# Attention scores in two transformer layers: one 72-row matmul per tile, or three 32-row matmuls in four row groups

### What does this kernel compute?

```python
# layer 0: 512 fixed keys, no mask
score = jnp.einsum('bhsd,bhtd->bhst', qh, kh) / jnp.sqrt(jnp.float32(DH))   # DH = 8
attn = jax.nn.softmax(score, axis=-1)
a = jnp.einsum('bhst,bhtd->bhsd', attn, vh)
# layer 1: keys from x itself, 1024 of them, causal; q and k are layer-normed
scores = jnp.einsum('bshd,bthd->bhst', q / jnp.sqrt(Hd).astype(q.dtype), k)
scores = jnp.where(future[None, None, :, :], jnp.finfo(scores.dtype).min, scores)
attn = jax.nn.softmax(scores, axis=-1)
ctx = jnp.einsum('bhst,bthd->bshd', attn, v)
```

### What was edited?

Each head gets a row group of 32 partitions: partition 4 f + r of a group of four heads holds feature f, with key part r for r < 3, and r = 3 for the row of the maximum. `KT` holds the keys so; `QT[:, x]` holds query part x, three times over. A score is now three matmuls (x = 0, 1, 2) of 32 rows that add up in PSUM. One step X of the plan does two heads for the exponentials and two heads of the other parity for the maxima; its twelve matmuls go x by x, so that four in a row are in four row groups. Two maxima are one reduction over two banks; the ring has two such pairs instead of four banks. The value matmuls are issued in two halves of the columns, three pairs later; there are 12 exponential tiles instead of 8. The stacks are built by DMAs from SBUF to SBUF; the scratch tensors in DRAM are gone. In the second attention the first two diagonal blocks share one tile.

```diff
-NSLOT = 8
-AHEAD_L0, AHEAD_L1 = 8, 20
+NSLOT = 12
+AHEAD_L0, AHEAD_L1 = 4, 5
-SHIFT_LEAD = 6
+SHIFT_LEAD = 3
+LATE = 3
...
+    diag = [(((0, 0, P), (1, P, 2 * P)), c, True), (((2, 0, 3 * P),), c, True), (((3, 0, 4 * P),), c, True)]
+    if c == 0:
+        return diag
+    return [full[0], diag[0], full[1], diag[1], full[2], diag[2], full[3]]
...
-        QSA = sb("QSA", [P, B * NH * S], BF16)
-        KSB = sb("KSB", [P, 2 * NH * S], BF16)
+        QT = sb("QT", [P, 3, NCH, NH // 4, CH], BF16)
+        KT = sb("KT", [P, NCH, NH // 4, CH], BF16)
...
+                def stack(u):
+
+                    c, g = u // 4, u % 4
+                    feats = slice(32 * g, 32 * g + 32)
+                    sp.wait_ge(sm(f"parts{a}"), (a + 1) * c + 1)
+                    for r in range(3):
+                        load(QT[r::4, :, c, g, :], PARTS[feats, c % 2, 0], f"rows{g}")
                     if a == 0:
                         return
-                    sp.wait_ge(sm("parts1"), 2 * c + 1)
-                    unstack_q(scrQ1[c], PARTS[0], f"scr1_{2 * c}")
                     sp.wait_ge(sm("parts1"), 2 * c + 2)
-                    unstack_k(scrK1[c], PARTS[1], f"scr1_{2 * c + 1}")
...
+                    for r in range(3):
+                        load(KT[r::4, c, g, :], PARTS[feats, c % 2, 1, r, :], f"rows{g}")
...
-                def ring_bank():
-                    if m >= 4:
-                        ring_freed(m - 3)
-                    return bank(m % 4)
+                def ring_slot():
+                    if m >= 2:
+                        ring_freed(m - 1)
+                    return PS[m % 2][:, :].rearrange("p (w t) -> p w t", w=2)
...
+                    for x in range(3):
+                        if mx:
+                            for w in range(2):
+                                rows = slice(32 * max_heads[w], 32 * max_heads[w] + 32)
+                                for st, o, width in pieces:
+                                    mm = pe.matmul(slot[:, w, o:o + width], max_queries[rows, x, st * P:(st + 1) * P],
+                                                   max_keys[rows, 0:width], start=(x, o) == (0, 0), stop=x == 2 and not diag)
+                                if x == 2 and not diag:
+                                    mm.then_inc(sm(f"mxp{a}"), 1)
+                        if e:
+                            for w in range(2):
+                                rows = slice(32 * heads[w], 32 * heads[w] + 32)
+                                if x == 0 and n + w >= 3:
+                                    pe.wait_ge(sm(f"p{a}"), n + w - 2)
...
+                                mm = pe.matmul(score_bank(n + w)[:, 0:CH - off], keys[rows, :], queries[rows, x, :],
+                                               start=x == 0, stop=x == 2)
+                                if x == 2:
+                                    mm.then_inc(sm(f"sc{a}"), 1)
...
-                            mm = pe.matmul(dst[:, o:o + w], QS[0:SHIFT_ROW, 2 * b + c, 4 * g + i, s0:s0 + P],
-                                           KSof(b, t0)[0:SHIFT_ROW, 4 * g + i, tl:tl + w], start=True, stop=not diag)
...
-                        pe.matmul(score_bank(n)[:, 0:CH - off], KSof(b, tt * P)[0:ROWS, 4 * g + i, tl:tl + P],
-                                  QS[0:ROWS, 2 * b + c, 4 * g + i, off:CH], start=True, stop=True)\
-                            .then_inc(sm(f"sc{a}"), 1)
...
-                        for i in range(4):
-                            pe.matmul(bank(6)[32 * i:32 * i + 2 * DH, off:CH], Vof(b, tt)[:, 4 * g + i, :],
-                                      PR[:, pv % NSLOT, off:CH], start=k2 == 0, stop=k2 == len(groups) - 1)\
-                                .then_inc(sm(f"pv{a}"), 1)
+                        mid = (off + CH) // 2 if k2 and CH - off > 2 * P else off
+                        cols = (slice(off, mid), slice(mid, CH))[half]
+                        if cols.start < cols.stop:
+                            for i in range(4):
+                                mm = pe.matmul(bank(6)[32 * i:32 * i + 2 * DH, cols], Vof(b, tt)[:, 4 * g + i, :],
+                                               PR[:, (pv + 2 * (i % 2) + i // 2) % NSLOT, cols],
+                                               start=k2 == 0, stop=k2 == len(groups) - 1 and half == 1)
...
-                        dve.tensor_reduce(MX[:, u % 2, t0 // CH, st, i0:i0 + nh],
-                                          bank(m % 4)[:, 0:nh * w].rearrange("p (i t) -> p i t", i=nh), AX, ALU.max)\
+                            ins = dve.tensor_reduce(MX[:, u % 2, tc, st, par::2],
+                                                    PS[m % 2][:, :].rearrange("p (i t) -> p i t", i=2)[:, :, o:o + w], AX, ALU.max)
```

More of the change, by code:

```diff
@@ L31 @@
 RB = 30
-SHIFT_ROW = 9 * DH
-ROWS = SHIFT_ROW + 3
-NSLOT = 8
-AHEAD_L0, AHEAD_L1 = 8, 20
-STACK_BEHIND = ({0: ((1, 0),), 1: ((1, 1),), 2: ((1, 2), (2, 0)), 3: ((2, 1),), 4: ((2, 2), (3, 0)), 5: ((3, 1),), 6: ((3, 2),)},
-                {0: ((1, 0), (1, 1), (1, 2)), 5: ((2, 0), (2, 1)), 6: ((2, 2),), 7: ((3, 0),), 8: ((3, 1),), 9: ((3, 2),)})
-SHIFT_LEAD = 6
+NSLOT = 12
+AHEAD_L0, AHEAD_L1 = 4, 5
+STACK_BEHIND = ({0: (4, 5), **{u: (u + 5,) for u in range(1, 11)}},
+                {0: (4, 5), 1: (6,), 2: (7,), 5: (8, 9), 6: (10,), 7: (11,), 8: (12, 13), 9: (14,), 10: (15,)})
+SHIFT_LEAD = 3
+LATE = 3
+FINISH_LEAD = 6
 FP = 4
@@ L53, in max_items @@
     _, c, _ = unit
[L54 to L63, removed]
+    full = [(((st, 0, CH),), 0, False) for st in range(CH // P)]
+    if not causal:
+        return full
+    diag = [(((0, 0, P), (1, P, 2 * P)), c, True), (((2, 0, 3 * P),), c, True), (((3, 0, 4 * P),), c, True)]
+    if c == 0:
+        return diag
+    return [full[0], diag[0], full[1], diag[1], full[2], diag[2], full[3]]
 def exp_groups(unit, causal):
@@ L87, in attention_plan @@
     units = attention_units()
-    ring, at = [], []
+    ring, at, left = [], [], []
     for u, unit in enumerate(units):
-        items = max_items(unit, causal)
-        for n, item in enumerate(items):
-            if n == 6 and u >= 1:
+        left.append([(item, par) for item in max_items(unit, causal) for par in (1, 0)])
+        for n in range(len(left[u])):
+            if n == 3 and u >= 1:
                 at.append(len(ring))
                 ring.append(("T", u - 1))
[L95 to L101, removed]
+            if causal and u in (4, 6) and 5 <= n < 13:
+                ring.append(("N", u // 2, n - 5))
+            if causal and u in (5, 7) and 5 <= n < 13:
+                ring.append(("R", u // 2, n - 5))
+            if not causal and u in (0, 2, 4) and n == 5:
+                ring.append(("Q", u // 2 + 1))
+            ring.append(("M", u))
+        if causal and u in (4, 6):
+            ring.append(("Q", u // 2))
     at.append(len(ring))
@@ L104, in attention_plan, with pairs_in @@
     ahead = [min(n + (AHEAD_L1 if causal else AHEAD_L0), len(ring)) for n in at] + [len(ring)]
[L105 to L116, removed]
+    steps = []
+    seen = [0] * len(units)
+    def pairs_in(entries):
+        return sum(entry[0] == "M" for entry in entries)
@@ new lines, in emit @@
+    def emit(pair, upto, done):
+        entries = ring[done:upto]
+        if pair:
+            first = next((n for n, entry in enumerate(entries) if entry[0] in ("M", "T")), None)
+            if first is None or entries[first][0] == "T":
+                steps.append(("X", pair, None))
+                pair = None
+            if pair:
+                entries.insert(0, entries.pop(first))
+        for entry in entries:
+            if entry[0] != "M":
+                steps.append(entry)
+                continue
+            u = entry[1]
+            odd = sum(par for _, par in left[u])
+            wanted = 1 - pair[2] if pair else int(2 * odd >= len(left[u]))
+            n = next((n for n, (_, par) in enumerate(left[u]) if par == wanted), 0)
+            steps.append(("X", pair, (u,) + left[u].pop(n) + (seen[u],)))
+            seen[u] += 1
+            pair = None
+        if pair:
+            steps.append(("X", pair, None))
+        return max(done, upto)
@@ L118, in attention_plan, with late_half @@
+    done = emit(None, ahead[0], 0)
+    halves, finish, finish_from = [], [], 0
+    j = 0
+    def late_half(j):
+        nonlocal finish_from
+        u, k, half = halves[j]
+        steps.append(("V", u, k, half))
+        if half == 1 and k == len(exp_groups(units[u], causal)) - 1:
+            steps.append(("O", u))
+            if u % 4 == 3:
+                finish.extend(("F",) + units[u][:2] + (i,) for i in range(FP))
+                finish_from = j + LATE + FINISH_LEAD
     for u, unit in enumerate(units):
@@ L119, in attention_plan @@
         groups = exp_groups(unit, causal)
-        for k, _ in enumerate(groups):
-            for i in range(4):
[L122 to L132, removed]
@@ L133, in attention_plan @@
-        if u % 4 == 3:
```

(195 more changed lines are left out.)

176 lines of the change are left out of this document (53 added, 123 removed).

### What does the profiler show before the change?

The page is one execution under the profiler, slowest core; times in us unless marked ns, Lnnn a source line. Parts: engine busy times, 40 slices in busy tenths (PEclk is TensorE's granted clock), DMA queues, the critical chain, the costliest instruction groups (busy, mean ns, idle before and its releaser), DMA issues.

```text
span 821.4 us, 11887 instructions
## 1 busy us (share of the span) xinstructions
PE 696.0 (85%) x3787; PEld 281.7 (34%) x3787; DVE 630.5 (77%) x1650; ACT 406.9 (50%) x819; POOL 137.5 (17%) x462
## 2 busy tenths in 40 slices
PE   5885999999999748799372988999999999894995
PEld 4431232223232133454141533334433333132642
DVE  7774978998988356879968989898649898115798
ACT  4722278788888704120060255377787477652100
POOL 1004112120211000000000154122335322211000
PEclk9885599999999968879785599599999999876699
DMA  4123022210000000000006330131310000000001
GB/s 133 39 44 90 26 76 63 72 29 14 15 15 13 9 7 1 12 1 0 0 1 172 99 80 19 47 78 47 86 48 18 11 9 8 7 7 8 1 0 51
DMA packets 17344, 29.91 MB, mean 36 GB/s; under 512 B 5097, under 2 KB 13561, under 8 KB 16121
## 3 DMA queue, kind: packets, MB, share of 16 engines
q1 hardware_dynamic: 17282, 29.16, 13.7%
HBM read 18.25 MB, written 6.16 MB: 30 GB/s over the span
## 4 chain that ended last, share of the span: by engine, by line
PE 56%; DVE 31%; issue 4%; ACT 4%; DMA 2%; POOL 2%; SPq 1%; DVEq 0%; ACTq 0%; POOLq 0%
PE PS L897 15%; PE PS L847 14%; PE PS L879 14%; DVE X L1233 7%; DVE MX L1344 6%; ACT PR L995 3%; PE PS L770 2%; DVE XD L1383 2%; DVE st L1066 2%; PE PS L850 1%; PE PS L718 1%; DVE XN L1076 1%; PE PS L570 1%; DVE X L1205 1%; PE PS L859 1%
## 5 line engine op out<-in xcount | busy, mean ns | idle before, releaser
L1344 DVE TENSOR_REDUCE MX<-PS 128x1 f32<-128x512 f32 (+3 forms) x560 | 340.6, 666 | 77.1 <-PE PS L850 39.1
L995 ACT ACTIVATE PR<-PS 128x512 f32<-128x512 f32 (+3 forms) x640 | 300.1, 539 | 118.6 <-PE PS L879 115.7
L847 PE MATMUL PS<-KSB,QSA 72*128 72x512 bf16 (+3 forms) x640 | 226.4, 384 | 21.1 <-DVE MX L1344 6.9
L879 PE MATMUL PS<-QSA,KSB 75*128 75x512 bf16 (+3 forms) x640 | 217.2, 366 | 6.7 <-ACT PR L995 5.2
L897 PE MATMUL PS<-PR,V 128*16 128x512 f32 (+3 forms) x1280 | 157.0, 559 | 3.3 <-ACT PR L995 1.3
L879 PEld LDWEIGHTS PS<-QSA,KSB 75*128 75x128 bf16 x640 | 60.2, 100 | 187.5 <-ACT PR L995 136.4
L547 POOL TENSOR_SCALAR_AFFINE_SELECT PR<-PR 128x128 f32<-128x128 f32 x256 | 74.8, 304 | 167.3 <-ACT PR L995 163.0
L847 PEld LDWEIGHTS PS<-KSB,QSA 72*128 72x128 bf16 x640 | 66.2, 104 | 84.8 <-DVE MX L1344 36.6
L1233 DVE SCALAR_TENSOR_TENSOR X<-PS,SEL,X 128x128 f32<-128x128 f32 x256 | 71.3, 344 | 3.1 <-PE PS L718 1.4
L718 PE MATMUL PS<-We,XD 128*128 128x512 f32 x128 | 67.4, 661 | 3.8 <-DVE X L1233 3.7
L924 ACT ACTIVATE XD<-PS 128x512 f32<-128x512 f32 x24 | 17.8, 766 | 101.0 <-PE PS L564 101.0
(11 more groups left out here) (185 smaller groups left out, 562.7 us busy)
## 6 DMA issues: line engine op xcount, KB each, us to landing
QSA<-scr_q SPq DMA_DIRECT2D x18, 384.0 KB
KSB<-scr_k SPq DMA_DIRECT2D x12, 384.0 KB
XD<-OG SPq DMA_DIRECT2D x128, 32.0 KB
scr_q<-XD SPq DMA_DIRECT2D x24, 128.0 KB, 2.4
QSA<-scr_q SPq DMA_DIRECT2D x12, 192.0 KB
scr_k<-XN SPq DMA_DIRECT2D x12, 128.0 KB, 2.4
KSB<-scr_k SPq DMA_DIRECT2D x6, 192.0 KB
X<-in_L_attn_queries SPq DMA_DIRECT2D x2, 512.0 KB, 3.8
```

The lines of the kernel that those rows point to most:

```text
L847: mm = pe.matmul(dst[:, o:o + w], QS[0:SHIFT_ROW, 2 * b + c, 4 * g + i, s0:s0 + P], KSof(b, t0)[0:SHIFT_ROW, 4 * g + i, tl:tl + w], start= ...
L879: pe.matmul(score_bank(n)[:, 0:CH - off], KSof(b, tt * P)[0:ROWS, 4 * g + i, tl:tl + P], QS[0:ROWS, 2 * b + c, 4 * g + i, off:CH], start=T ...
L995: act.activation(PR[:, n % NSLOT, off:CH], score_bank(n)[:, 0:CH - off], ACT.Exp)\
L1344: dve.tensor_reduce(MX[:, u % 2, t0 // CH, st, i0:i0 + nh], bank(m % 4)[:, 0:nh * w].rearrange("p (i t) -> p i t", i=nh), AX, ALU.max)\
```

### What were the times without the change?

| what | value |
|---|---|
| median of 3 runs | 824.03 us (823.68 to 835.02) |
| the profiled execution | 823.13 us, its span 821.4 us |
| busy in the span: PE, VectorE (DVE), ScalarE (ACT), GpSimd (POOL) | 696.0, 630.5, 406.9, 137.5 us |
| maxima, L1344 (DVE) | 560 instructions, 340.6 us |
| exponentials, L995 (ACT) | 640 instructions, 300.1 us |
| score matmuls, L847 (for the maxima) and L879 (for the exponentials) | 640 and 640, 226.4 and 217.2 us |
| value matmuls, L897 | 1280 records, 157.0 us |
| mask matmuls, L850 | 256, 56.0 us |
| chain of work that ended last | PE 56%, DVE 31%, issue 4%, ACT 4% |

### What was predicted before the run?

TensorE was taken to bound each round, falling from 3.06 to 2.85 us in the first attention. Savings of 13 us there, about 9 us in the second and 6.3 us from DRAM made 28 us: 796 us, range 752 to 838.

### Faster or slower?

The kernel now needs 11.7% more time.

The changed kernel is slower: 923.44 us in the median of four runs (917.28 to 933.02) against 828.30 us for the kernel before in the same runs; the ratio is 1.117, with a 95% interval of 1.111 to 1.122.

A forecast was written before the change was run, and what follows sets the result against it.

The forecast's parts named there:

- Score work of 1.6 us for eight scores: Both attentions' rounds: 24 matmuls of 32 rows, four at a time, take 1.6 us instead of 1.74 us for eight.
- profiting less: Second attention, 96 narrower rounds: masks, narrow tiles and unpaired steps gain less, about 9 us in all.
- Value matmuls unchanged at 1.05 us a round: Value matmuls of each round keep their 1.05 us, so scores and values together take 2.65 us.
- the sum: Savings added up: 13 us first attention, about 9 us second, 6.3 us DRAM trip, together 28 us.
- 0.2 us of waiting a round put back: Each round: a score pair waits for the exponential two before it, adding 0.2 us for a round of 2.85 us.
- The round of before, 3.06 us: First attention before the change: one round, value group to value group, takes 3.06 us, 0.27 us of it waiting.
- the 0.21 us that I wanted to win: First attention: gain per round from 3.06 to 2.85 us, over 64 rounds 13 us.
- VectorE at 2.3 us a round: Maxima of each round: VectorE falls to about 2.3 us from 2.48, two maxima sharing one instruction's fixed cost.
- The trip through DRAM, 6.3 us: Query stack: dropping the trip through DRAM removes a 6.3 us wait; the other stages stay.
- The rival: the row groups overlap only twofold, 865 us: Score matmuls: scores take 2.6 us, a round 3.7 us, adding 40 us in the first attention; slower given 0.14.

### Why was the prediction wrong?

I predicted 796 us (752 to 838) and 60% for faster; measured were 923 us against 828. The direction was wrong. The main cause is that TensorE, which bounds both attentions, got more work of its own instead of less, because a score step that fills only two of the four row groups takes as long as a full one. TensorE was busy for 794.5 us against 696.0. Sorted step by step, its own work at the full clock rose from 174.8 to at least 181.1 us in the first attention and from 224.0 to 256.2 us in the second, some 39 to 45 of the 106 us that the two attentions lost in the traces. The lower clock took 33 to 43 us of them, and waiting 18 us. That score matmuls are on the path is shown by leaving out the third of three: the kernel took 850 us, 72 us less. How the loss divides between the three is known only roughly, by the sorting.

- *Score work of 1.6 us for eight scores, in every round of four heads against 128 keys.* Right for a full step: twelve matmuls in four row groups take 0.75 us where four matmuls took 0.87, so eight scores take 1.5 us. The step that failed was counting all steps as full. A step that has exponentials or maxima alone leaves two row groups empty and still takes 0.75 us for two heads, which took 0.43 us before. There are 100 lone exponential steps among 320. An estimate from these times for the first attention, from its first exponentials on: 97 full steps win 11 us, 46 lone ones lose 15, and 48 more value groups, from the splitting in halves, lose 7. Letting maxima go ahead of transposes made full steps of 27 lone ones of each kind and took 13 us off; the kernel took 906 us. For the second attention I had set the unpaired steps down as "profiting less"; they lose: 69 of them have 0.61 us of own work each where two single matmuls had 0.36 us, 17 of the 32 us that PE's own work grew there.
- *Value matmuls unchanged at 1.05 us a round.* They are split in halves, 2 x 0.56 against 0.98 us, which the sum left out. But putting them back whole made the kernel about 24 us slower still: without a half between two steps, PE stands longer for ScalarE.
- *0.2 us of waiting a round put back, since only three score banks serve pairs of scores.* The mechanism was right, the size too small. A unit of the first attention is four rounds. Its seven full steps, two lone ones, the transposes and the values come to about 11.45 us (7 x 0.755 + 2 x 0.75 + 0.33 + 6 x 0.56 + 0.98) of its 12.98 us: 1.5 us of waiting, 0.38 a round. Some 0.9 us of it lies at one place, the unit's start, where two score steps follow one another without values between and the copy of the accumulated values delays the exponentials: these two take 1.19 and 1.24 us. With exponentials half as wide the kernel took 31 us less.
- *The round of before, 3.06 us.* It was read from one round that held a wait. Most units of the first attention took 11.6 us, 2.90 a round, so 0.16 us of the 0.21 us that I wanted to win was never there. After, a steady unit's round took 3.25 us instead of the 2.85 forecast.
- *VectorE at 2.3 us a round.* Two maxima in one reduction took 1.22 us, so four took 2.44 where they had taken 2.48: next to nothing was saved. This did not decide the time, as TensorE bounds the round.
- *The clock was not in the sum; it was put at nothing.* At the end of both attentions TensorE waits for GpSimd to split the last maxima (2.7 and 3.3 us), and the granted clock is 0.50 afterwards, for 30.7 us in the first. Finishing those maxima earlier, with the same matmuls, kept the clock at 1.00 through the last units of both attentions and brought the kernel to 895 us, 25 us less. The two levels are those that the Trainium skill names ("TensorE: Matmul & The Clock Gate", Part 1): a gate that is at half rate by default and that activity opens. The trace agrees in that only 0.50 and 1.00 occur, and that the low one follows a wait.
- *The trip through DRAM, 6.3 us.* The wait is gone, and the first score matmul of the first attention starts 5.8 us sooner. But the maxima that run ahead of the first exponentials are half-empty steps, and this lead-in takes 20.4 us instead of 16.2, so that the first matmuls for exponentials start only 1.6 us sooner. In the second attention they start some 6 us later after the end of the first (187.1 against 181.0 us): in the lead-in TensorE now stands 11.7 us for VectorE, which is still busy with other preparation (3.6 us before).

```profile
498.34 1.14 PE L837 MATMUL PS<-KT,QT 32*128 32x384 bf16 x6 [11.70 <-DVE MX L1357]
```

- *The rival: the row groups overlap only twofold, 865 us.* It had the right side for the wrong reason. Overlap is fourfold within a step: four matmuls start within 0.01 us and the next four follow 0.22 us later. The Trainium skill gives 3.07 times for four such tiles ("TensorE: Matmul & The Clock Gate", Part 3, Measured speedup vs the span model). Here a full step is 12 x 0.217 / 0.755 = 3.4 times as fast as twelve matmuls one after another, if each took the 0.217 us at which the score matmuls of before followed each other, and a lone one half of that.

What stays open: the runs took the costs away one at a time, not together (13 us for 27 lone steps, 31 for half exponentials, 25 for the two waits at the ends), the wider steps around the masks of the second attention were not tried by themselves, and neither were the 1.2 GHz stretches at its start.

### What carries over to other kernels?

Packing four matmuls into row groups pays only in steps that fill all four: here three matmuls replaced one, so a step with two groups empty cost 0.75 us against 0.43 us, and a plan with a third of such steps lost what the full ones won. When two streams are locked together step by step, count first how many steps really have both, and where the reader of one stalls the other. At a stage's tail look for a wait of a few us on a busy TensorE: by the run times the two waits here, 6 us together, cost 25 us, mostly through the clock.

### What did the hardware show that I had not expected?

A single wait of 2.7 us after 167 us at the full clock was followed by 30.7 us at 1.2 GHz, although PE was busy 13.5 of the next 14 us; the stretch held through dense work. Its length is not fixed, and what sets it stays open: with two query parts of three, the clock was low for only 6.8 us around the like wait of 2.8 us (windows of that run), and in the kernel before for 13.7 us around a wait of 2.6 us in the last unit of its second attention.

```profile
268.00:274.50 6.50, 4.13 (x24) 0.83 (x24) 6.02 (x35) 1.97 (x5) 1.27 (x5) 0.50 0.09 21
275.00:282.00 7.00, 6.60 (x63) 1.57 (x61) 1.27 (x5) 6.38 (x13) 0.00 (x0) 1.00 0.02 4
```

A score step of 32-row matmuls hands over to the values 0.10 us later than its three issues alone (0.755 against 3 x 0.217), and a half value group takes 0.56 us where half of a whole one would be 0.49 us. The kernel before shows a like price, 0.32 us from its last score matmul to the values against 0.22 us between score matmuls; so it does not come with the 32 rows alone, and a value group in two halves pays it twice.
